# Gate and up products of two units by two token chunks as seven block products

**Profiler page.** How to read it: one execution, slowest core, us unless ns; L and a number is a source line. 1 busy time by engine, 2 the same in 40 slices (tenths; PEclk the granted TensorE clock), 3 DMA queues, 4 the chain that set the end, 5 groups by cost and what they waited for, 6 DMA issues and landing times.

```text
span 506.5 us, 6673 instructions
## 1 busy us (share of the span) xinstructions
PE 494.2 (98%) x2238; PEld 409.5 (81%) x2238; DVE 213.2 (42%) x334; ACT 214.4 (42%) x389; POOL 133.0 (26%) x126
## 2 busy tenths in 40 slices
PE   4999999999999999999999999999999999999996
PEld 4788788888888888888888888888888888888884
DVE  2865543333333333334655443333333333544534
ACT  5344344433433344443544344443444333654442
POOL 0021132223222222223222352223222222262210
PEclk9999999999999999999999999999999999999999
DMA  7974660300403004012030030300400000000202
GB/s 172 361 169 70 97 153 0 124 0 0 124 1 94 30 0 124 0 47 79 0 126 0 2 123 1 123 2 0 124 0 0 0 1 0 0 1 0 84 0 83
DMA packets 51263, 29.30 MB, mean 58 GB/s; under 512 B 32176, under 2 KB 45104, under 8 KB 51248
## 3 DMA queue, kind: packets, MB, share of 16 engines
q1 hardware_dynamic: 51248, 29.13, 20.5%
HBM read 27.02 MB, written 2.10 MB: 57 GB/s over the span
## 4 chain that ended last, share of the span: by engine, by line
PE 95%; DVE 2%; SPq 1%; DMA 1%; issue 0%; ACT 0%; DVEq 0%
PE bank L624 60%; PE bank L635 20%; PE bank L639 10%; PE bank L567 2%; DMA l_nat<-in_L_cond_weight_dram 1%; PE bank L546 1%; DVE w_nat L721 1%; PE bank L683 1%; PE bank L538 1%; SPq L188 1%; PE bank L504 0%; PE bank L552 0%; DVE x_f L788 0%; DVE x_f L836 0%; SPq L204 0%
## 5 line engine op out<-in xcount | busy, mean ns | idle before, releaser
L817 DVE SCALAR_TENSOR_TENSOR h_f<-g_f,w_pass,bank 128x512 f32<-128x512 f32 x96 | 71.8, 747 | 172.5 <-PE bank L624 172.3
L432 ACT ACTIVATE h_hi<-h_f 128x512 fp32r<-128x512 f32 x112 | 70.8, 632 | 172.8 <-DVE h_f L817 150.2
L624 PE MATMUL bank<-x_hi,gu_hi 128*128 128x512 f32 x448 | 138.3, 390 | 0.0
L624 PE MATMUL bank<-x_hi,gu_lo 128*128 128x512 f32 x448 | 138.1, 389 | 0.0
L624 PE MATMUL bank<-x_lo,gu_hi 128*128 128x512 f32 x448 | 138.1, 389 | 0.0
L825 DVE TENSOR_TENSOR h_lo<-h_f,h_hi 128x512 fp32r<-128x512 f32 x112 | 79.3, 708 | 77.6 <-ACT h_hi L432 77.6
L298 POOL TENSOR_TENSOR gu_lo<-raw_gu,gu_hi 128x512 fp32r<-128x512 f32 x48 | 61.9, 1290 | 178.3 <-ACT gu_hi L389 178.3
L624 PEld LDWEIGHTS bank<-x_lo,gu_hi 128*128 128x128 f32 x448 | 84.1, 188 | 17.5
L624 PEld LDWEIGHTS bank<-x_hi,gu_lo 128*128 128x128 f32 x448 | 84.1, 188 | 17.5
L624 PEld LDWEIGHTS bank<-x_hi,gu_hi 128*128 128x128 f32 x448 | 83.9, 188 | 17.2
L428 ACT ACTIVATE g_f<-bank 128x512 f32<-128x512 f32 x96 | 57.3, 597 | 78.7 <-PE bank L624 78.7
(11 more groups left out here) (82 smaller groups left out, 195.2 us busy)
## 6 DMA issues: line engine op xcount, KB each, us to landing
raw_gu<-n_L_cond_skill_gate_dram SPq DMA_DIRECT2D x8, 512.0 KB, 3.8
raw_gu<-in_L_cond_skill_up_dram SPq DMA_DIRECT2D x8, 512.0 KB, 5.4
raw_dn<-n_L_cond_skill_down_dram SPq DMA_DIRECT2D x8, 512.0 KB, 6.2
l_nat<-in_L_cond_weight_dram SPq DMA_DIRECT2D x4, 512.0 KB, 5.6
x_nat<-in_x_dram SPq DMA_DIRECT2D x4, 512.0 KB, 9.8
raw_gu<-_L_cond_shared_gate_dram SPq DMA_DIRECT2D x4, 512.0 KB, 5.5
raw_gu<-in_L_cond_shared_up_dram SPq DMA_DIRECT2D x4, 512.0 KB, 6.3
raw_dn<-_L_cond_shared_down_dram SPq DMA_DIRECT2D x4, 512.0 KB, 7.2
```

The costliest lines, as they stand in the source:

```text
L432: nc.scalar.activation(h_hi[:, c, :], h_f[:, c, :], ACT.Copy).then_inc(hhi_ok, 1)
L624: mm = nc.tensor.matmul(bank[:, :], w[:, slot, a * KD + k, :], y[:, k, tokens(b, c)], start=(n == 0), stop=(n == 3 * KD - 1))
L817: nc.vector.scalar_tensor_tensor(out=h_f[:, c, :], in0=g_f[:, c, :], scalar=w, in1=lin_ps[:, :], op0=ALU.mult, op1=ALU.mult).then_inc(h_ok, 1)
```

**Timings so far.**

- time, median of 3 runs: 510.5 us (508.44 to 510.52)
- profiled execution: 508.29 us, span 506.5 us
- PE (TensorE matmul) busy: 494.2 us, 98%
- DVE (VectorE) busy: 213.2 us, 42%
- ACT (ScalarE) busy: 214.4 us, 42%
- POOL (GpSimd) busy: 133.0 us, 26%
- granted TensorE clock: 0.9 or more of full speed in every slice

**Task.**

```python
x = x + x @ W_base.T + b_base + 2.0 * lora(x, As, Bs, cond)            # L0
x = x + x @ (sum_g cond[b, g] * weight[g] * mask).T + bias             # L1
# L2: top-2 of 8 experts by cond, and one shared expert; hidden size 1024
mlp = lambda g_w, u_w, d_w: (gelu(x @ g_w) * (x @ u_w)) @ d_w
x = x + mlp(shared) + w1 * mlp(expert1) + w2 * mlp(expert2)
# L3: one expert, argmax of cond; hidden size 512
x = x + (silu(x @ wu.T + bu) * (x @ wg.T + bg)) @ wd.T + bd
```

**Change tried.** Two units by two chunks with two feature blocks are a 2 x 2 by 2 x 2 block product; it is made from seven block products instead of eight (Winograd's form of Strassen's), for gate (`a` = 0) and up (`a` = 1). The operands are the blocks and four combinations of them: `S1` to `S4` of the weights, made by GpSimd for every pair, and `T1` to `T4` of the tokens, made by VectorE for every layer and entry. High and low parts are made of all fourteen. M1 is copied by ScalarE into a second bank, and partial sums leave and enter PSUM on the way (`copy_u2`, `copy_u3`, `add_c22`, `add_c12`). A pair has four hidden tiles; its down products stand in the next pair's matmuls. All loops are unrolled. Entry 0's result is transposed by VectorE in 32 x 32 blocks and stored in pieces of 128 bytes, where TensorE transposed it before; the L3 weights are transposed into the buffers of the raw weights and are loaded later.

```diff
+B11, B21, B22, T1, T2, T3, T4 = range(7)
+A11, A12, A22, S1, S2, S3, S4 = range(7)
+ORDER = (0, 2, 1, 3)
...
+        b_ps = [banks[5], banks[4]]
+        a_ps, e_ps = banks[6], banks[7]
...
+            def combine(n):                        # GpSimd
...
+                nc.gpsimd.tensor_tensor(s_f[:, :, 0, :], raw_block(n, 0, 1), raw_block(n, 1, 1), ALU.add
+                nc.gpsimd.tensor_tensor(s_f[:, :, 2, :], raw_block(n, 0, 0), raw_block(n, 0, 1), ALU.subtract
+                nc.gpsimd.tensor_tensor(s_f[:, :, 1, :], s_f[:, :, 0, :], raw_block(n, 0, 0), ALU.subtract
+                nc.gpsimd.tensor_tensor(s_f[:, :, 3, :], raw_block(n, 1, 0), s_f[:, :, 1, :], ALU.subtract
...
+            def weights(n):
+                combine(n)
+                low_a1(n, 0)
+                low_a22(n)
+                low_s(n, 0)
+                low_a1(n, 1)
+                low_s(n, 1)
...
+            for n in range(NSB):
...
+                if n + 1 < NSB:
+                    weights(n + 1)
+                low_dn(n)
...
+            def seed(j):                           # ScalarE
+                act.wait_ge(m1_mm, j + 1)
+                if j >= 2:
+                    act.wait_ge(h_ok if j % 2 else g_ok, 4 * (j // 2 - 1) + 3)
+                nc.scalar.activation(b_ps[j % 2][:, :], a_ps[:, :], ACT.Copy).then_inc(m1_cp, 1)
+            def copy_u2(j):
+                act.wait_ge(m6_mm, j + 1)
...
+                nc.scalar.activation(u_f[:, 0, :], b_ps[j % 2][:, :], ACT.Copy).then_inc(u2_cp, 1)
...
+                    copy_u2(2 * n)
+                    nonlinear(n, 0)
+                    high_h(n - 1, 2)
+                    high_h(n - 1, 3)
+                if n + 1 < NSB:
+                    high_a1(n + 1, 0)
+                    high_a22(n + 1)
+                    high_s(n + 1, 0)
+                seed(2 * n + 1)
+                nonlinear(n, 1)
+                if n + 1 < NSB:
+                    high_a1(n + 1, 1)
+                nonlinear(n, 2)
+                copy_u2(2 * n + 1)
+                nonlinear(n, 3)
...
+                high_h(n, 0)
+                if n + 1 < NSB:
+                    high_s(n + 1, 1)
+                high_dn(n)
+                if n + 1 < NSB:
+                    seed(2 * n + 2)
+                high_h(n, 1)
...
+            def product(j, bank, w, t, start, made, w_low=None):   # TensorE
...
+                nc.tensor.matmul(bank[:, :], gu_hi[:, n % 2, a, w, :], t_hi[b][:, t, :], start=start, stop=False,
+                nc.tensor.matmul(bank[:, :], gu_lo[:, n % 2, a, w, :], t_hi[b][:, t, :], start=False, stop=False,
+                nc.tensor.matmul(bank[:, :], gu_hi[:, n % 2, a, w, :], t_lo[b][:, t, :], start=False, stop=True,
...
+            def m6(j):
+                pe.wait_ge(m1_cp, j + 1)
+                pe.wait_ge(sc_hi, j + 1)
+                product(j, b_ps[j % 2], S2, T2, False, m6_mm, (sc_lo, j + 1))
+            def m7(j):
+                pe.wait_ge(u2_cp, j + 1)
+                product(j, b_ps[j % 2], S3, T3, False, m7_mm)
+            def m4(j):
+                pe.wait_ge(u3_cp, j + 1)
...
+                product(j, b_ps[j % 2], A22, T4, False, m4_mm, (a22_lo, j // 2 + 1))
+            def m3(j):
+                pe.wait_ge(c22_ok, j + 1)
+                product(j, e_ps, S4, B22, False, m3_mm)
...
+            for n in range(1, NSB):
+                for a in range(2):
+                    j = 2 * n + a
+                    m6(j)
+                    m2(j)
+                    down(n - 1, 2 * a)
+                    m7(j)
+                    m5(j)
+                    if j + 1 < 2 * NSB:
+                        m1(j + 1)
+                    down(n - 1, 2 * a + 1)
+                    m4(j)
+                    m3(j)
+            for i in range(4):
+                down(NSB - 1, i)
...
+            def add_c22(j):                        # VectorE
+                dve.wait_ge(m5_mm, j + 1)
+                dve.wait_ge(u3_cp, j + 1)
...
+                nc.vector.tensor_tensor(u_f[:, 1, :] if j % 2 else g_f[:, 2, :], e_ps[:, :], u_f[:, 1, :], ALU.add
...
+                    add_c12(2 * n - 1)
+                    gate(n - 1, 3)
+                    low_h(n - 1, 2)
+                    copy_u3(2 * n)
+                    add_c22(2 * n)
+                    low_h(n - 1, 3)
...
+                add_c12(2 * n)
+                gate(n, 0)
...
+                low_h(n, 0)
+                copy_u3(2 * n + 1)
+                add_c22(2 * n + 1)
+                gate(n, 1)
...
+                low_h(n, 1)
...
+                gate(n, 2)
```

More of the change, by code:

```diff
@@ L133, in cond_residual_stack @@
         s_l1 = [sem(f"l1_in{n}") for n in range(G // 2)]
-        s_raw = [sem(f"raw_in{n}") for n in range(QPP)]
+        s_rgu = [sem(f"raw_gu_in{n}") for n in range(QPP)]
+        s_rdn = [sem(f"raw_dn_in{n}") for n in range(QPP)]
         s_l3 = [sem(f"l3_in{b}") for b in range(B)]
@@ L164, in tokens, with xt_tile, x_ready, x_block @@
             return slice(b * T + c * MOVE, b * T + (c + 1) * MOVE)
-        def xt_bank(b, c, k):
-            return banks[2 * k + c] if b == 0 else tp_ps[k]
-        x2_bank = xt_bank
+        def xt_tile(c, k):
+            return T1 + 2 * c + k
         def m_bank(b):
-            return banks[5] if b == 0 else tp_ps[0]
+            return banks[5] if b == 0 else banks[4]
         def be_bank(b):
-            return banks[4] if b == 0 else tp_ps[1]
-        def l2_unit(j):
-            return j // UPQ, j % UPQ
+            return banks[4] if b == 0 else banks[7]
+        def x_ready(group, m, c):
+            if group < B:
+                return x2_f, 4 * group + 2 * c + m + 1
+            return acc_out, 4 * (group - B) + 2 * c + m + 1
+        def x_block(b, m, c):
+            return x_f[:, m, tokens(b, c)]
+        def t_source(b, i):
+            if i == B11:
+                return x_block(b, 0, 0)
+            if i == B21:
+                return x_block(b, 1, 0)
+            if i == B22:
+                return x_block(b, 1, 1)
+            return t_f(i - T1)
+        def t_source_ready(group, i):
+            if i == B11:
+                return x_ready(group, 0, 0)
+            if i == B21:
+                return x_ready(group, 1, 0)
+            if i == B22:
+                return x_ready(group, 1, 1)
+            return t_ok[i], group + 1
+        def gu_loaded(n):
+            q = n // 2
+            if q < NQUAD:
+                return s_rgu[q % QPP], 32 * (q // QPP + 1)
+            return l3gu_ok, 4 * (q - NQUAD + 1)
+        def dn_loaded(n):
+            q = n // 2
+            if q < NQUAD:
+                return s_rdn[q % QPP], 16 * (q // QPP + 1)
+            return l3dn_ok, 2 * (q - NQUAD + 1)
+        def raw_block(n, k, u):
+            j = 2 * (n % 2) + u
+            return raw_gu[:, n // 2 % QPP, :, k, j * P:(j + 1) * P]
+        def raw_down(n):
+            j = 2 * (n % 2)
+            return raw_dn[:, n // 2 % QPP, j:j + 2, :]
+        def out_bank(c, n):
+            return (banks[5], banks[6], banks[4], banks[7])[2 * c + n]
         @block.sync
@@ L280, in _, with raw_free @@
[L280 to L286, removed]
+            def raw_free(q):
+                sp.wait_ge(s_ok, 4 * (2 * q + 2))
+                sp.wait_ge(a1_lo, 2 * (2 * q + 2))
+                sp.wait_ge(a22_lo, 2 * q + 2)
+                sp.wait_ge(dn_lo_ok, 2 * q + 2)
@@ new lines, in _ @@
+            sp.wait_ge(r_idx, B)
+            for q in range(QPP, NQUAD):
+                raw_free(q - QPP)
+                b, p, slot = q // (PASSES * QPP), q // QPP % PASSES, q % QPP
+                if p == 0:
+                    load_shared(slot)
+                else:
+                    if slot == 0:
+                        e = sp.value_load(top_i[0:1, b, p - 1:p], min_val=0, max_val=G - 1)
+                    load_expert(e, slot)
+                if q == 2 * QPP - 1:
+                    sp.wait_ge(x2_mm, 4 * B)
+                    for b in range(B):
+                        load_l3(b)
@@ new lines, in _ @@
+            for c in range(CH):
+                for m in range(KD):
+                    sp.wait_ge(o_ok, 2 * c + m + 1)
+                    for i in range(NQ):
+                        sp.dma_start(out[0, c * MOVE:(c + 1) * MOVE, m * P + i * Q:m * P + (i + 1) * Q
+                                         ].rearrange("(f p) q -> p f q", p=Q),
+                                     o_f[i * Q:(i + 1) * Q, m, c * MOVE:(c + 1) * MOVE
+                                         ].rearrange("p (f q) -> p f q", q=Q)).then_inc(stored, 16)
@@ L288, in _ @@
+            for c in range(CH):
+                for n in range(2):
+                    sp.wait_ge(out_ok[n], c + 1)
+                    t0 = c * TC + 2 * n
+                    sp.dma_start(out_t[:, 1, t0:t0 + 2, :], x_nat[:, 0, t0:t0 + 2, :]).then_inc(stored, 16)
+            sp.wait_ge(stored, 16 * (CH * KD * NQ + CH * 2))
         @block.gpsimd
@@ L304, in x3_low @@
```

(330 more changed lines are left out.)

548 lines of the change are left out of this document (232 added, 316 removed).

**Outcome.** The kernel now needs 5.5% more time.

The changed kernel takes 538.72 us (median of 4 runs, 534.21 to 543.93) against 509.5 us: a ratio of 1.0547, 95% interval 1.049 to 1.0605. It is slower; 479 us, with a range of 472 to 490 us, was forecast. The profiled execution took 534.21 us.

A forecast was written before the change was run, and what follows sets the result against it. TensorE was taken to bound the kernel, busy for 494.19 us of the span; 510.5 us less 38.1 us of matmuls saved plus 7 us given back at the ends made 479.4 us, forecast as 479 us, 80% range 472 to 490 us.

The forecast's parts named there:

- TensorE sets the time, and six matmuls of 72 go: TensorE's busy time bounds the kernel; six fewer matmuls per pair over 28 pairs save 38.1 us, leaving 14.95 us a pair.
- No regular stall: New hand-overs inside a product set: 2.0 to 2.7 us of other matmuls between them, each needing about 0.9 to 1.6 us.
- VectorE's load: VectorE's 14 operations a pair, at 0.6 to 0.75 us for 512 columns, come to about 9.8 us, under TensorE's time.
- The other two engines: Per pair, ScalarE's 17 operations come to about 10.4 us and GpSimd's work to about 10.1 us, under TensorE's time.
- The strongest way to the other side: ScalarE, VectorE and GpSimd queues miss hand-overs by 1.4 us or more a pair: 518 us; slower by over 0.5%, chance 0.05.
- The price of a matmul: On TensorE, one matmul costs 0.2265 us at a granted clock of 1.00, from 1,678 matmuls in 380.00 us.
- The ends: First pair's hand-overs and token combinations give back 5 us; last pair's down products, token combinations and small-piece store 2 us.

**Why the prediction was wrong.**

- **TensorE sets the time, and six matmuls of 72 go.** The first is right for the kernel before: 0.2264 us per matmul and no gap from 100 to 400 us. The second is right too: 2,056 matmuls for 2,238 in all. But the saving holds only if TensorE stays fed, and it did not: a pair of units took 16.98 us and not 14.95, against 16.30 before.

- **"No regular stall", the step that failed.** The prediction said that the new hand-overs have 2.0 to 2.7 us of other matmuls between them and need 0.9 to 1.6 us. One of them is the sum after the product M6, which ScalarE copies out of its bank before M7 adds to the bank. The prediction left out that the copy overwrites a buffer row which VectorE must first have read: for the up sets in the addition of M3 of the gate set, for the gate sets in the last gating of the pair before. So the hand-over does not begin with M6 but with the M3 before it, and runs through VectorE's queue in program order. In one such hand-over of the trace it took 4.18 us from the end of M3 to the start of M7, and TensorE, with 12 matmuls to do in it, had run out of them 1.40 us before its end.

- **The main cause of the 538.7 us is this chain through one row of the buffer.** With one more row for the copy of the gate sets and nothing else changed, VectorE as slow as before, the kernel took 494.8 us, 44 us less, and a pair 15.37 us. With the row as it was, and one low-part operation of VectorE moved behind the chain, it took 506.5 us. The row alone is not enough for the loss: the chain must also be longer than TensorE's 12 matmuls, and it is so by VectorE's order and its slowed operations. With the single row kept and GpSimd's weight work cut to one sixteenth of the columns, the stall all but went too, at 497.4 us.

- **VectorE's load was mis-sized.** The prediction priced its 14 operations a pair at 0.6 to 0.75 us, 9.8 us in all. From 100 to 400 us their durations add up to 11.3 us per pair, and VectorE was busy for 12.4 us of 16.98, with the token combinations and low parts of the next entry or layer in it, which the count left out. Of the 14, the operations with both operands in SBUF took 1.131 us (gating) and 0.844 us (low part), those with one in PSUM 0.68 to 0.74 us. With GpSimd's weight work cut as said they took 0.752 and 0.689 us. That run leaves work out, so its time is no forecast of a kernel, but it shows what lengthens the operations. The Trainium skill says the same in "SBUF — State Buffer", section "Who interferes with whom": a VectorE instruction with two SBUF inputs contends with a GpSimd instruction that reads SBUF, one with at most one SBUF input does not, outside the two-port modes. The trace agrees, 1.131 against 0.737 us for the same gating. The other two engines came near their prices: GpSimd 10.3 us a pair for 10.1, ScalarE 9.6 us for 10.4, though it has 18 operations a pair and not 17.

- **The strongest way to the other side, as the prediction had it,** was that the in-order queues miss the hand-overs by 1.4 us or more a pair, so that a pair takes 16.3 us or more and the kernel 518 us. A pair took 16.98 us, so that is what happened in outcome; the row that ties the queues together was not named, and the case was given a chance of 0.05. The wait that caused it could be read in the code of the copy.

- **The price of a matmul was mis-sized.** It was taken as 0.2265 us; the block products came every 0.2335 us and the down products every 0.2297 us, 0.4 us a pair or some 10 us in all. With 32 bytes of padding ahead of the token tiles, on top of the third row, the distance was 0.227 us again. The time then was 492.6 us against 494.8 us, with overlapping intervals: once the matmuls were faster, gaps came back.

- **The ends.** 7 us were allowed, from no row. The kernel with the third row is 16 us over the forecast; 28 x (15.37 - 14.95) = 12 us of that is the price of the matmuls and small gaps, so by this estimate, which takes the pairs outside 100 to 400 us as equal to those inside, the ends were about 4 us too cheap. With GpSimd's work cut as well the time is 487.6 us, 7.2 us less, of which the stretch from 100 to 400 us holds 1.6 us, so part of the ends hangs on GpSimd's weight work. The split was not measured further.

**What to carry to other kernels.**

For a new hand-over, list every wait of the copy, the one for the buffer that it overwrites as well as the one for its data, and follow each back to TensorE through the engine's program order; the longest chain, not the shortest, has to fit in the matmuls between. One more buffer row of 2 KB a partition was worth 44 us here, where engines with some 30% of idle time had looked safe. Price an operation of VectorE by where its operands lie and by what GpSimd does at that time.

**What the runs showed of the hardware.**

A 128 x 512 fp32r matmul came every 0.2335 us when its moving tile started 32 bytes beyond a multiple of 64 bytes, and every 0.2272 us when it started at one, at a granted clock of 1.00 in both. The padding that did it moved the token tiles and the tiles allocated behind them; these last no matmul of the stretch reads. The down products, whose own tiles start at a multiple of 64 bytes in both, went from 0.2292 to 0.2270 us with them. Before the padding the first two distances in a group of six down products were 0.231 us, the last 0.227 us; whether they lag behind the block products ahead of them, and why the start of a tile matters at all, is open. Only these two places were measured.
